# Route transposes two blocks at a time, x behind the gather, and two stores moved to ScalarE's queue

**Profiler page.** One profiled execution on the slowest core, in us unless ns is written; L12 is line 12 of the kernel. 1 busy time (PEld: TensorE's weight loads), 2 busy tenths in 40 slices (PEclk: granted clock), 3 DMA queues, 4 the chain that ended last, 5 costly groups with the idle time before them and its releaser, 6 DMA issues.

```text
span 284.8 us, 4492 instructions
## 1 busy us (share of the span) xinstructions
PE 280.5 (98%) x1276; PEld 233.8 (82%) x1276; DVE 168.8 (59%) x265; ACT 112.3 (39%) x221; POOL 109.1 (38%) x75
## 2 busy tenths in 40 slices
PE   8999999999999999999999999999999999999995
PEld 8888888888888888888888888888888888888884
DVE  1798655666655456665545566655545666555674
ACT  2868542344444222444432234444322344443340
POOL 2001395443343344433433444334334443343340
PEclk9999999999999999999999999999999999999999
DMA  5731595444333444543333544423434443332203
GB/s 149 247 94 59 164 287 159 129 129 124 92 95 94 110 129 129 129 109 100 88 108 110 129 129 129 115 86 105 99 110 129 129 129 106 98 98 66 74 0 147
DMA packets 17984, 33.55 MB, mean 118 GB/s; under 512 B 2778, under 2 KB 8410, under 8 KB 17980
## 3 DMA queue, kind: packets, MB, share of 16 engines
q1 hardware_dynamic: 17788, 33.24, 41.7%
q0 software_dynamic: 48, 0.13, 0.2%
q10 hardware_dynamic: 144, 0.13, 0.1%
HBM read 32.18 MB, written 1.31 MB: 118 GB/s over the span
## 4 chain that ended last, share of the span: by engine, by line
PE 96%; DMA 2%; DVE 1%; issue 0%; POOLq 0%; DVEq 0%
PE gate_ps L682 11%; PE gate_ps L681 11%; PE gate_ps L680 11%; PE up_ps L682 10%; PE up_ps L680 10%; PE up_ps L681 10%; PE acc L682 10%; PE acc L681 10%; PE acc L680 10%; PE acc L694 1%; DMA gathered<-in_cond_w,table_row 1%; DMA itok_sb<-in_itok 1%; PE acc L714 0%; PE acc L787 0%; PE acc L786 0%
## 5 line engine op out<-in xcount | busy, mean ns | idle before, releaser
L329 POOL TENSOR_TENSOR inter<-inter,route_bc 128x512 f32<-128x512 f32 x64 | 104.1, 1630 | 162.6 <-DVE inter L533 134.9
L539 DVE TENSOR_TENSOR inter_lo<-inter,inter_hi 128x512 fp32r<-128x512 f32 x64 | 75.1, 1177 | 0.2
L371 ACT ACTIVATE dp_hi<-dp_raw 128x256 fp32r<-128x256 f32 x32 | 13.2, 417 | 150.6 <-PE acc L682 150.6
L524 DVE TENSOR_TENSOR dp_lo<-dp_raw,dp_hi 128x256 fp32r<-128x256 f32 x32 | 14.3, 448 | 92.0 <-ACT dp_hi L371 92.0
L680 PE MATMUL gate_ps<-h_hi,gu_hi 128*128 128x512 f32 x128 | 49.9, 390 | 0.0
L680 PE MATMUL up_ps<-h_hi,gu_hi 128*128 128x512 f32 x128 | 49.9, 390 | 0.0
L533 DVE TENSOR_TENSOR inter<-silu_sb,up_ps 128x512 f32<-128x512 f32 x64 | 44.0, 687 | 9.9 <-ACT silu_sb L378 5.4
L682 PE MATMUL gate_ps<-h_hi,gu_lo 128*128 128x512 f32 x128 | 49.8, 389 | 0.0
L681 PE MATMUL gate_ps<-h_lo,gu_hi 128*128 128x512 f32 x128 | 49.8, 389 | 0.0
L682 PE MATMUL up_ps<-h_hi,gu_lo 128*128 128x512 f32 x128 | 49.8, 389 | 0.0
L681 PE MATMUL up_ps<-h_lo,gu_hi 128*128 128x512 f32 x128 | 49.8, 389 | 0.0
(11 more groups left out here) (100 smaller groups left out, 205.4 us busy)
## 6 DMA issues: line engine op xcount, KB each, us to landing
route_bc<-routing_dram SPq DMA_DIRECT2D x60, 256.0 KB, 3.9
gu_raw<-in_gu_w SPq DMA_DIRECT2D x32, 256.0 KB, 3.9
dp_raw<-in_dp_w SPq DMA_DIRECT2D x32, 128.0 KB, 2.0
xt_sb<-in_x_t SPq DMA_DIRECT2D x2, 512.0 KB, 5.5
route_bc<-routing_dram SPq DMA_DIRECT2D x8, 128.0 KB, 2.9
out_t<-out_sb SPq DMA_DIRECT2D x3, 256.0 KB, 2.0
x_sb<-in_x SPq DMA_DIRECT2D x2, 256.0 KB, 3.8
x_sb<-in_x SPq DMA_DIRECT2D x1, 512.0 KB, 4.2
```

The costliest lines, as they stand in the source:

```text
L329: pool.tensor_tensor(inter[:, j, :], inter[:, j, :], route_bc[:, s, half * HALF:(half + 1) * HALF], ALU.mult).then_inc(weighted, 1)
L371: act.activation(dp_hi[:, s, :], dp_raw[:, s, :], ACT.Copy).then_inc(dp_hi_ready, 1)
L524: dve.tensor_tensor(dp_lo[:, s, :], dp_raw[:, s, :], dp_hi[:, s, :].bitcast(f32), ALU.subtract).then_inc(dp_ready, 1)
L539: dve.tensor_tensor(inter_lo[:, j, :], inter[:, j, :], inter_hi[:, j, :].bitcast(f32), ALU.subtract).then_inc(inter_ready, 1)
```

**Old kernel.**

| | before |
|---|---|
| time, median of 3 runs | 286.68 us (286.6 to 286.95) |
| time of the profiled execution | 286.66 us |
| its span | 284.8 us |
| TensorE (PE) busy | 280.5 us, 98% |
| VectorE busy | 168.8 us, 59% |
| ScalarE busy | 112.3 us, 39% |
| GpSimd busy | 109.1 us, 38% |
| DMA engines of queue 1 | 41.7%, 17788 packets, 33.24 MB |
| route_bc loads of 256 KB, issue to landing | 3.9 us |
| gu_raw loads of 256 KB, issue to landing | 3.9 us |
| stores of 256 KB, issue to landing | 2.0 us |

**Reference program.**

```python
cond = einsum('bct,bcd->bdt', x, cond_w[itok])       # 32 batches, 32 channels, 256 times -> h
h = cond.reshape(1024, 256)                          # 1024 tokens, 256 features
logits = h @ gate_w.T                                # 64 experts
topv, topi = top_k(logits, 8)
W = zeros((1024, 64)).at[arange(1024)[:, None], topi].set(softmax(topv))
gate, up = einsum('nh,eih->nei', h, gu_w)            # split, 64 inner features of each expert
inter = silu(gate) * up * W[:, :, None]
out = einsum('nei,ehi->nh', inter, dp_w)
sh_out = (silu(h @ sh_gate_w.T) * (h @ sh_up_w.T)) @ sh_down_w.T
out = x + out + sigmoid(h @ sh_gate1_w.T) * sh_out
```

**Patch.** The router's weights of a token are laid out so that two blocks of 128 tokens stand side by side in 128 columns, and one transpose turns both: two transposes for a half instead of four. The shared gate has its own tile and its own transpose (once, in the second half), copied and stored by ScalarE to a DRAM table of its own. The table of the routes in DRAM becomes four pieces of 64 rows of 256 tokens, so a row of an expert is read as four pieces of 1 KB (two for a half) instead of one of 4 KB (2 KB). The load of x's first groups is issued behind the gather, not ahead of it. Of the five stores at the end ScalarE issues the last two, where SyncE issued four and ScalarE one.

```diff
--- before.py
+++ after.py
@@ -41,7 +41,8 @@
     AX = mybir.AxisListType
 
 
-    routing_dram = nc.dram_tensor("routing_dram", (EXPERTS + 1, TOKENS), f32, kind="Internal").ap()
+    routing_dram = nc.dram_tensor("routing_dram", (4, EXPERTS, 256), f32, kind="Internal").ap()
+    sh_routing_dram = nc.dram_tensor("sh_routing_dram", (BLOCKS, 128), f32, kind="Internal").ap()
 
 
     PIECES = [(0, 0, slice(0, HALF)), (0, 1, slice(0, HALF)), (1, 0, slice(HALF, TOKENS)),
@@ -95,9 +96,11 @@
         small = sb("small", [128, 2, 4 * TOP + 4])
         denom = sb("denom", [128, 2, 8])
         recip = sb("recip", [128, 2, 8])
-        route = sb("route", [128, BLOCKS, EXPERTS + 1])
+        route = sb("route", [128, 2, 2, 2, EXPERTS])
+        sh_route = sb("sh_route", [128, BLOCKS])
         logit_t = sb("logit_t", [LOGITS, HALF])
-        route_t = sb("route_t", [EXPERTS + 1, TOKENS])
+        route_t = sb("route_t", [128, 2, 256])
+        sh_route_t = sb("sh_route_t", [BLOCKS, 128])
         ident = sb("ident", [128, 128])
         warm = sb("warm", [128, 128])
 
@@ -157,6 +160,8 @@
         route_t_ps_ready = sem("route_t_ps_ready")
         route_t_ready = sem("route_t_ready")
         route_out = sem("route_out")
+        sh_route_t_ready = sem("sh_route_t_ready")
+        sh_route_out = sem("sh_route_out")
         gu_hi_ready = sem("gu_hi_ready")
         gu_ready = sem("gu_ready")
         dp_hi_ready = sem("dp_hi_ready")
@@ -223,8 +228,8 @@
                 sp.dma_start(xt_sb[:, :, n], x_t[:, n].rearrange("(k p) n -> p k n", p=128)).then_inc(xt_in[half], 16)
 
             load_xt(0)
+            sp.wait_ge(gather_issued, 1)
             load_x(0)
-            sp.wait_ge(gather_issued, 1)
             load_x(1)
             load_x(2)
             sp.wait_ge(x_in[1], 16)
@@ -242,16 +247,17 @@
             load_dp(2, 0)
 
             def store_route(half):
-                n = slice(half * HALF, (half + 1) * HALF)
                 sp.wait_ge(route_t_ready, half + 1)
-                sp.dma_start(routing_dram[:, n], route_t[:, n]).then_inc(route_out, 16)
+                sp.dma_start(routing_dram[2 * half:2 * half + 2, :, :].rearrange("b e n -> (b e) n"),
+                             route_t[:, half, :]).then_inc(route_out, 16)
 
             def load_route(p, s, n, arrived):
 
                 for e in range(2):
-                    row = routing_dram[bass.ds(p * 2 + e, 1), n]
-                    sp.dma_start(route_bc[e * INNER:(e + 1) * INNER, s, n],
-                                 row.to_broadcast([INNER, n.stop - n.start])).then_inc(arrived, 16)
+                    row = routing_dram[n.start // 256:n.stop // 256, bass.ds(p * 2 + e, 1), :]
+                    sp.dma_start(route_bc[e * INNER:(e + 1) * INNER, s, n].rearrange("p (b n) -> p b n", n=256),
+                                 row.rearrange("b e n -> e b n").to_broadcast([INNER, (n.stop - n.start) // 256, 256])
+                                 ).then_inc(arrived, 16)
 
             halves = [slice(0, HALF), slice(HALF, TOKENS)]
             store_route(0)
@@ -262,8 +268,9 @@
             sp.wait_ge(route_out, 32)
             load_route(0, 0, halves[1], route_first_in[0][1])
             load_route(1, 1, halves[1], route_first_in[1][1])
-            sp.dma_start(sh_route_bc[:, :], routing_dram[EXPERTS:EXPERTS + 1, :].to_broadcast([INNER, TOKENS])
-                         ).then_inc(sh_route_in, 16)
+            sp.wait_ge(sh_route_out, 16)
+            sp.dma_start(sh_route_bc[:, :], sh_routing_dram.rearrange("b n -> (b n)").rearrange("(a n) -> a n", a=1)
+                         .to_broadcast([INNER, TOKENS])).then_inc(sh_route_in, 16)
 
             def refill_route(i, s):
 
@@ -298,7 +305,7 @@
             refill_dp(last, 0)
             refill_route(last, 1)
 
-            for n, (half, k, cols) in enumerate(PIECES[:-1]):
+            for n, (half, k, cols) in enumerate(PIECES[:3]):
                 sp.wait_ge(out_ready, n + 1)
                 sp.dma_start(out_t[k * 128:k * 128 + 128, cols], out_sb[:, k, cols]).then_inc(stored, 16)
             sp.wait_ge(stored, 16 * len(PIECES))
@@ -398,8 +405,12 @@
 
             def route_t_copy(half):
                 act.wait_ge(route_t_ps_ready, half + 1)
-                act.activation(route_t[:, half * HALF:(half + 1) * HALF], acc[0:EXPERTS + 1, half, :], ACT.Copy
-                               ).then_inc(route_t_ready, 1)
+                act.activation(route_t[:, half, :], acc[:, half, 0:256], ACT.Copy).then_inc(route_t_ready, 1)
+
+            def sh_route_store():
+                act.activation(sh_route_t[:, :], acc[0:BLOCKS, 1, 256:384], ACT.Copy).then_inc(sh_route_t_ready, 1)
+                act.wait_ge(sh_route_t_ready, 1)
+                act.dma_start(sh_routing_dram, sh_route_t[:, :]).then_inc(sh_route_out, 16)
 
             def router_exp(half):
 
@@ -443,6 +454,7 @@
             router_exp(1)
             silu(0, 3, True)
             route_t_copy(1)
+            sh_route_store()
             shared_silu(0)
             shared_silu(1)
             shared_split_dp()
@@ -474,9 +486,10 @@
             for j in range(SLOTS - LAG, SLOTS):
                 inter_split(PAIRS // 2 - 1, j, False)
 
-            half, k, cols = PIECES[-1]
-            act.wait_ge(out_ready, len(PIECES))
-            act.dma_start(out_t[k * 128:k * 128 + 128, cols], out_sb[:, k, cols]).then_inc(stored, 16)
+            for n in (3, 4):
+                half, k, cols = PIECES[n]
+                act.wait_ge(out_ready, n + 1)
+                act.dma_start(out_t[k * 128:k * 128 + 128, cols], out_sb[:, k, cols]).then_inc(stored, 16)
 
 
         @block.vector
@@ -579,13 +592,13 @@
                 dve.wait_ge(router_step, steps[0])
                 step(dve.reciprocal(recip[:, half, :], denom[:, half, :]))
                 dve.wait_ge(exp_ready, 2 * half + 2)
-                step(dve.tensor_tensor(route[:, b4, 0:EXPERTS], shifted[:, b4, 0, :], shifted[:, b4, 1, :],
-                                       ALU.subtract))
+                weights = route[:, half, :, :, :].rearrange("p r b e -> p b r e")
+                masked = shifted[:, b4, :, :].rearrange("p (b r) x e -> p b r x e", r=2)
+                step(dve.tensor_tensor(weights, masked[:, :, :, 0, :], masked[:, :, :, 1, :], ALU.subtract))
                 dve.wait_ge(router_step, steps[0])
-                dve.tensor_copy(route[:, b4, EXPERTS], recip[:, half, 4:8]).then_inc(route_ready, 1)
-                dve.tensor_tensor(route[:, b4, 0:EXPERTS], route[:, b4, 0:EXPERTS],
-                                  recip[:, half, 0:4].rearrange("p (b e) -> p b e", e=1)
-                                  .to_broadcast([128, 4, EXPERTS]), ALU.mult).then_inc(route_ready, 1)
+                dve.tensor_copy(sh_route[:, b4], recip[:, half, 4:8]).then_inc(route_ready, 1)
+                dve.tensor_tensor(weights, weights, recip[:, half, 0:4].rearrange("p (b r e) -> p b r e", r=2, e=1)
+                                  .to_broadcast([128, 2, 2, EXPERTS]), ALU.mult).then_inc(route_ready, 1)
 
             def shared_split_gu():
                 dve.wait_ge(sh_gu_hi_ready, 1)
@@ -735,9 +748,11 @@
             def route_transpose(half):
 
                 pe.wait_ge(route_ready, 2 * half + 2)
-                for b in range(4):
-                    mm = pe.transpose(acc[0:EXPERTS + 1, half, b * 128:b * 128 + 128],
-                                      route[:, 4 * half + b, :], ident[:, :])
+                for b in range(2):
+                    mm = pe.transpose(acc[:, half, b * 128:b * 128 + 128],
+                                      route[:, half, b, :, :].rearrange("p b e -> p (b e)"), ident[:, :])
+                if half == 1:
+                    mm = pe.transpose(acc[0:BLOCKS, 1, 256:384], sh_route[:, :], ident[:, :])
                 mm.then_inc(route_t_ps_ready, 1)
 
             def product(i, j, part, bank, done):
```

**Effect.** The edit hardly moved the run time (+0.45%).

The changed kernel took 288.02 us (median of 7 runs, 287.6 to 288.4) beside 286.68 us of the kernel before: the ratio is 1.0045, with a 95% interval of 1.0035 to 1.0056. It is 1.3 us slower, where 0.4 us less was forecast; the time lies above the range.

The account below looks back on a forecast made before the run. TensorE was taken to bound the kernel, busy 280.5 of 284.8 us. The sum was 286.68 - 0.3 (transposes) - 0.1 (start), about 286.25 us, range 285.6 to 286.9.

Parts of the forecast that it names:

- fewer transposes: Route transposes on TensorE's path: 0.25 and 0.34 us for the two halves in place of twice 0.44, saving about 0.3 us.
- the start: TensorE's start, with the gather issued ahead of all 1 MB of x: 0.1 us gained.
- The gather lands 0.1 to 0.3 us sooner: At the start, without x's first 256 KB ahead in the DMA engines, the gather may land 0.1 to 0.3 us sooner.
- x's last part lands near 10.3 us, in time for 10.5: At the start, x issued behind 5.3 us: its last piece lands near 10.3 us and is needed at about 10.5.
- the way to lose: At the start, x's last piece lands near 11.5 us, TensorE waits a microsecond: 287.3 us; chance of slower 0.14.
- Route rows in small pieces are off the path: Route refills: a buffer has some 10 us between release and next use, so slower landing costs nothing.
- Four times as many pieces land later: Route refills: rows in four times as many, smaller pieces take longer than 3.9 us to land.
- ScalarE's extra copy and issue, and the last stores, cost nothing: ScalarE's 0.8 us idle ahead of the shared silu covers the extra copy and issue; the last store changes nothing.

**Why the prediction was wrong, and why the kernel is slower.**

The main cause: the change cut TensorE's work by 0.26 us and gave it two new waits, of 0.9 us each, on data that the change itself made late. With the slower pace right around them they moved TensorE back by 1.06 and 1.21 us. The first wait is for x: moving x's load behind the gather, alone, cost 0.81 us (287.36 us beside 286.55). The second is for gu_lo, the low part of an expert pair's weights, whose load stood in the queue behind two slow refills of the routes: with x's order put back this wait of 0.9 us stayed, and the rest of the change cost 0.52 us net of its savings (287.07 us beside 286.55; ratio 1.0014, 1.0000 to 1.0028). The two make up the 1.34 us between 288.02 and 286.68 as well as the scatter of the runs can tell. The prediction had neither: its terms were 0.3 us for fewer transposes and 0.1 us for the start (286.28 us as they stand, given as 286.25), and nothing for the routes.

Point by point:

- *Fewer transposes save 0.3 us.* Right. Two transposes took 0.22 us on the chain of waits where four took 0.44, and the separate one of the shared gate about 0.11 (the products on either side of the group stand 0.79 us apart with it and 0.68 without); at a product behind both groups the delay against the kernel before shrank from 0.79 to 0.53 us, so 0.26 us was saved.
- *The gather lands 0.1 to 0.3 us sooner.* Right: it took 3.0 us in place of 3.2, and the first conditioning product started at 8.32 in place of 8.59 us.
- *x's last part lands near 10.3 us, in time for 10.5.* This term of the sum was mis-sized. It landed at 11.14 us (issued at 6.32, 4.82 us in flight), TensorE stood 0.93 us, and what was counted as a gain of 0.1 us, the gather's included, was a loss of 0.79. The DMA view of 0 to 16 us shows why, in 40 slices of 0.4 us: before (first line) and after (second line).

```profile
GB/s 0 0 0 0 0 25 145 46 113 225 353 348 328 348 177 220 190 210 384 305 343 389 269 251 253 353 335 315 348 292 233 236 18 0 0 0 0 0 20 113
```

```profile
GB/s 0 0 0 0 0 17 130 49 297 282 312 271 102 21 31 195 218 233 366 379 248 56 166 317 394 335 256 230 246 292 294 282 351 359 233 69 20 0 0 0
```

  From 4.8 to 6.0 us the engines used to move 328, 348 and 177 GB/s; after the change they moved 102, 21 and 31: SyncE issued nothing between 2.1 and 5.4 us. The difference, 700 GB/s over 0.4 us slices, is 0.28 MB, about the 256 KB that had been moved behind the gather. The queue was empty just where the engines had time, and those bytes were then on the path. The prediction took over the latencies of the old order and did not ask what filled the engines in that gap. It named this as the way to lose, at 287.3 us, and that part alone measured 287.36 us.
- *Route rows in small pieces are off the path, since a route buffer has 10 us of room.* This is the step that failed, with a term put at nothing. The 10 us are about what the loop has; at the first refill of the kernel before it was 6.3 us, from the buffer's release at 34.48 to the next product on it at 40.76. In the changed kernel GpSimd stood 1.51, 3.04 and 2.32 us for the first refills, and its late product of inter did not itself stop TensorE. But the loads of gu and dp stand in the same queue behind two refills. The gu load issued at 36.37 us landed after 7.32 us, at 43.69, in place of 3.9. The timeline shows what followed (start us, us, what):

```profile
42.90 2.54 POOL L336 TENSOR_TENSOR inter<-inter,route_bc 128x512 f32<-128x512 f32 x2 [1.51 <-DMA route_bc<-routing_dram]
43.72 0.63 ACT L371 ACTIVATE gu_hi<-gu_raw 128x512 fp32r<-128x512 f32 x1 [1.58 <-DMA gu_raw<-in_gu_w]
44.38 1.60 DVE L531 TENSOR_TENSOR gu_lo<-gu_raw,gu_hi 128x512 fp32r<-128x512 f32 x1 [1.53 <-ACT gu_hi L371]
```

  VectorE's part took 1.60 us beside GpSimd's products, where its median is 0.68. TensorE, free near 45.2 us, got it at 46.1 us. As an estimate from these rows, an undisturbed VectorE would have been done at 45.06 us, just in time. So the slow load used up the room and GpSimd's hold on VectorE made the wait, and GpSimd's products stood there because their own refill was late: without its wait of 1.51 us they would, by the same estimate, have run from 41.39 to 43.93 us and ended before gu_lo began at 44.38.
- *Four times as many pieces land later.* The direction was right (5.6 us in place of 3.9), the reason was not. Pieces of 1 KB alone, 65 KB apart, landed in 4.0 us and left the time at 286.86 us beside 286.7. The same pieces 128 KB apart landed in 5.4 us, the gu load behind them in 7.42 us, and the kernel took 289.6 us beside 286.43. The changed kernel with its pieces 65 KB apart instead of 64 had refills of 3.9 us and no wait for gu_lo in its profile. So it is the distance that makes the reads slow: 64 and 128 KB are slow and 65 KB is not. In the change it is 64 KB because the shared gate's row left the table. Whether a power of two is needed or any multiple of 64 KB does it was not tried. The Trainium skill, DMA: Bandwidth & Descriptors, section Latency and other measured facts, tells of copies between HBM tensors whose rows lie a large power of two apart, 512 KiB and more, and run slower, and of padding by a few KiB as the cure. The runs here show the like in reads into SBUF at 64 and 128 KB, 5.6 and 5.4 us beside 4.0, and 1 KB of padding was enough. What in the memory makes it so was not measured.
- *ScalarE's extra copy and issue, and the last stores, cost nothing.* Right: ScalarE stood idle 0.84 us ahead of the shared silu, as before (0.80), since the extra copy of 0.25 us is paid for by a route copy of 0.38 in place of 0.59 us; and the last addition of VectorE ended 2.50 us before the end of the span, and 2.37 us after the change.

What stays open: whether quick refills alone would give the second loss back, and how much of the transposes' 0.26 us can be had at all. In neither kernel with the refills quick again did the median fall. The changed kernel with pieces 65 KB apart took 288.27 us beside 286.43, where the change itself took 288.02 beside 286.68; its one profile, of 287.48 us, has no wait for gu_lo, and no profile shows what the other three executions, 288.2 to 288.44 us, waited for. With x's order and rows of 4 KB both put back, and two stores for a half, the kernel took 287.06 us beside 286.7 (ratio 1.0005, 0.9986 to 1.0024), no gain. There the refills landed in 3.8 us, but GpSimd's gapless products held one splitting of VectorE for 3.09 us and TensorE waited 0.9 us near 45 us all the same. So the slow refills made the wait in the changed kernel's trace, and another collision of GpSimd and VectorE can make one as long. Where those products fall against VectorE's work was not steered in any run.

**What to carry to other kernels.**

A load that is taken off a queue to help another one must be asked for the gap it filled: if the engines stand idle there afterwards, its bytes come back on the path. The room of a buffer is not the room of its queue: for a slower load, look at what is issued behind it and when that is needed. And when a table's row count changes, look at the distance between pieces that are read together; if it has become a power of two, try a padded table and measure.

**What the runs showed of the hardware.**

- Broadcast reads of four 1 KB pieces for each partition, 256 KB in all, landed in 4.0 us with the pieces 65 KB apart, 5.6 us with 64 KB and 5.4 us with 128 KB, at about the same number of packets (30142, 29808 and 30142 in the whole kernel).
- A store of 128 KB whose outer dimension in DRAM is 2 landed in 4.95 and 5.35 us, at 48 GB/s in most slices; as two stores of 64 partitions the next load could be issued 2.66 us after the first of them.
- VectorE's subtraction of 128x256 with both inputs in SBUF took 3.09 us in place of 0.43 when GpSimd ran three products from SBUF without a gap.
